# Weighting gathered messages in place, with one comparison for all one-hots, in the last stage of a graph kernel

**Profiler page.** The page is one execution under the profiler, slowest core; times in us unless marked ns, Lnnn a source line. Parts: engine busy times, 40 slices in busy tenths (PEclk is TensorE's granted clock), DMA queues, the critical chain, the costliest instruction groups (busy, mean ns, idle before and its releaser), DMA issues. The chain is left out here.

```text
span 6541.2 us, 72268 instructions
## 1 busy us (share of the span) xinstructions
PE 4735.5 (72%) x22204; PEld 3653.0 (56%) x22204; DVE 3685.8 (56%) x7463; ACT 2136.8 (33%) x5299; POOL 3501.3 (54%) x3736
## 2 busy tenths in 40 slices
PE   4664788888888888887899999994555554554554
PEld 3443566666666666665688888883444443444443
DVE  4554899999999999998444444442222222222222
ACT  2332444444444444443555555550000000000000
POOL 1212767667667676764000000006777777777776
PEclk8776888888888888888899999997777777777777
DMA  6323766666666666664444444444444444444443
GB/s 98 112 112 94 208 197 199 195 197 198 197 197 196 197 198 196 196 198 141 176 191 192 190 190 189 190 188 127 119 121 119 119 119 121 119 120 120 119 120 109
DMA packets 430887, 1043.50 MB, mean 160 GB/s; under 512 B 135537, under 2 KB 228121, under 8 KB 405417
## 3 DMA queue, kind: packets, MB, share of 16 engines
q0 software_dynamic: 237248, 726.98, 38.2%
q1 hardware_dynamic: 132464, 308.49, 12.5%
q10 hardware_dynamic: 60792, 3.40, 1.1%
HBM read 743.19 MB, written 295.32 MB: 159 GB/s over the span
## 5 line engine op out<-in xcount | busy, mean ns | idle before, releaser
L618 POOL DMA_INDIRECT kvg<-kv_rows,src_idx x1666 | 1697.6, 1019 | 754.6 <-issue 502.1
L1326 POOL DMA_INDIRECT msg_in<-msg_rows,msg_idx x1666 | 1585.7, 952 | 556.4 <-issue 507.2
L1382 PE MATMUL sum_ps_c<-msg_in,hot 128*128 128x256 f32 x3332 | 1015.7, 478 | 1043.0 <-DMA msg_in<-msg_rows,msg_idx 1043.0
L1382 PEld LDWEIGHTS sum_ps_c<-msg_in,hot 128*128 128x128 f32 x3332 | 814.8, 249 | 1243.9 <-issue 1087.3
L1344 DVE SCALAR_TENSOR_TENSOR result<-sums_c,x_in 128x256 f32<-128x256 f32 x119 | 50.6, 425 | 1595.5 <-ACT sums_c L1370 1595.5
L871 PE MATMUL qe_ps<-q_win,onehotT 128*128 128x256 bf16 x4998 | 833.1, 337 | 6.6 <-DVE kvg L640 6.6
L646 DVE TENSOR_REDUCE score<-kvg 128x112 f32<-128x3584 f32 x119 | 786.0, 6605 | 0.0
L882 PE MATMUL sum_ps<-kvg,onehot 128*128 128x264 f32 x3332 | 765.2, 388 | 3.6 <-DVE kvg L715 3.6
L1370 ACT COPY sums_c<-sum_ps_c 128x256 f32<-128x256 f32 x119 | 44.3, 372 | 2066.3 <-PE sum_ps_c L1388 2032.0
L871 PEld LDWEIGHTS qe_ps<-q_win,onehotT 128*128 128x128 bf16 x4998 | 574.2, 119 | 200.7 <-issue 40.0
L882 PEld LDWEIGHTS sum_ps<-kvg,onehot 128*128 128x128 f32 x3332 | 626.4, 191 | 105.4 <-DVE kvg L715 5.1
(11 more groups left out here) (183 smaller groups left out, 5783.9 us busy)
## 6 DMA issues: line engine op xcount, KB each, us to landing
msg_rows<-msg SPq DMA_DIRECT2D x196, 1024.0 KB, 4.1
kvg<-kv_rows,src_idx POOLq DMA_INDIRECT x1666, 4.0
msg_in<-msg_rows,msg_idx POOLq DMA_INDIRECT x1666, 2.8
kv_rows<-kv POOLq DMA_DIRECT2D x98, 256.0 KB, 2.3
q_win<-q_rows SPq DMA_DIRECT2D x119, 192.0 KB, 4.2
q_rows<-q POOLq DMA_DIRECT2D x98, 192.0 KB, 2.4
agg_rows<-sums SPq DMA_DIRECT2D x119, 132.0 KB
x_in<-x_rows SPq DMA_DIRECT2D x119, 128.0 KB, 2.3
```

The lines of the kernel that those rows point to most:

```text
L618: pool.indirect_dma_start(out=kv[u][:, t, 0:2 * D], out_offset=None, in_=kv_rows, in_offset=bass.IndirectOffsetOnAxis(ap=src_idx[:, i, t:t ...
L1326: pool.indirect_dma_start(out=msg[u][:, t, :], out_offset=None, in_=msg_rows, in_offset=bass.IndirectOffsetOnAxis(ap=msg_idx[:, i, t:t + 1 ...
L1382: last = nc.tensor.matmul(sum_ps[u][:, :], hot[u][:, t, :], msg[u][:, t, :], start=t == 0, stop=t == B - 1 and isinstance(i, int) and i == 0)
```

**Starting point.**

| what | value |
|---|---|
| median of 3 runs | 6542.9 us |
| the profiled execution, its span | 6542.78 us, 6541.2 us |
| busy over the span: PE, DVE, ACT, POOL | 72%, 56%, 33%, 54% |
| the stage of the change | 4432 to 6541 us of the span |
| busy in 5500 to 6000 us: PE, DVE, ACT, POOL | 249.98, 122.67, 10.42, 378.75 us |
| granted clock and DMA share there | 0.73, 0.42 |

**Task.**

```python
all_msg = jnp.einsum('nf,rfo->rno', h, weight)          # one message per node and relation
msg = all_msg[rel_type, src] * norm                     # norm: one weight per edge
all_gate = jnp.einsum('nf,rf->rn', h, gate_weight[..., 0])
msg = msg * jax.nn.sigmoid(all_gate[rel_type, src])[:, None]
agg = jax.ops.segment_sum(msg, dst, num_segments=n_nodes)   # dst is sorted
x = x + jax.nn.relu(agg)
```

**Modification.** All 14 `hot` matrices of a block come from one `tensor_tensor` comparison without weights. The weights go onto the messages, in place, by one `tensor_tensor` over 128 x 3584 elements, for which PE now waits instead of the DMAs. `msg_in` has four buffers, all else but `x1_in` has two. SyncE reads each block's first row once and keeps it in a register. The products stay f32.

```diff
-        msg = [sb(f"msg_in{u}", [P, B, D]) for u in range(RING)]
+        SLOTS = 4
+        msg = [sb(f"msg_in{u}", [P, B, D]) for u in range(SLOTS)]
+        hot = [sb(f"hot{u}", [P, B, P]) for u in range(2)]
...
         @block.gpsimd
         def _(pool):
-            def body(j, u):
-                i, _, _ = step(j, u)
-                wait(pool, sum_done, i - 2)
+            for i in range(BLOCKS):
+                u = i % SLOTS
+                wait(pool, sum_done, i - SLOTS + 1)
                 pool.nop(nofuse=True)
                 for t in range(B):
                     pool.indirect_dma_start(
...
         @block.vector
...
-                for t in range(B):
-                    last = nc.vector.tensor_scalar(hot[u][:, t, :], iota_row[:, :],
-                                                   local_flat[:, bass.ds(i * B + t, 1)],
-                                                   weight_flat[:, bass.ds(i * B + t, 1)], ALU.is_equal, ALU.mult)
-                last.then_inc(hot_got, 1)
...
+            def one_hots(i):
+                v = i % 2
+                wide = [P, B, P]
+                wait(dve, sum_done, i - 1)
+                nc.vector.tensor_tensor(hot[v][:, :, :], iota_row[:, :].unsqueeze(1).broadcast_to(wide),
+                                        low_local[:, i, :].unsqueeze(2).broadcast_to(wide), ALU.is_equal)
+                if i > 0:
+                    nc.vector.tensor_scalar(onward[v][:, :], iota_row[:, :], low_shift[:, i:i + 1], None,
+                                            ALU.is_equal)
+
+            def scaled(i):
+                u = i % SLOTS
+                dve.wait_ge(msg_here[u], 16 * B * (i // SLOTS + 1))
+                nc.vector.tensor_tensor(msg[u][:, :, :], msg[u][:, :, :],
+                                        weight[:, i, :].unsqueeze(2).broadcast_to([P, B, D]), ALU.mult
+                                        ).then_inc(scaled_got, 1)
...
+            for i in range(BLOCKS):
+                one_hots(i)
+                scaled(i)
+                if i > 0:
+                    finish(i - 1)
+            finish(LAST)
...
         @block.tensor
         def _(pe):
-                wait(pe, hot_got, i + 1)
-                wait(pe, sums_got, i - 2)
-                pe.wait_ge(msg_here[u], 16 * B * (j + 1))
+            for i in range(BLOCKS):
+                u, v = i % SLOTS, i % 2
+                pe.wait_ge(scaled_got, i + 1)
+                wait(pe, sums_got, i - 1)
```

More of the change, by code:

```diff
@@ L1275, in sem @@
             return ctx.enter_context(nc.semaphore(name))
-        msg = [sb(f"msg_in{u}", [P, B, D]) for u in range(RING)]
+        SLOTS = 4
+        msg = [sb(f"msg_in{u}", [P, B, D]) for u in range(SLOTS)]
+        hot = [sb(f"hot{u}", [P, B, P]) for u in range(2)]
         x1 = [sb(f"x1_in{u}", [P, D]) for u in range(RING)]
-        hot = [sb(f"hot{u}", [P, B, P]) for u in range(RING)]
-        onward = [sb(f"onward{u}", [P, P]) for u in range(RING)]
-        sums = [sb(f"sums_c{u}", [P, D]) for u in range(RING)]
@@ L1282, in collect @@
-        result = [sb(f"result{u}", [P, D]) for u in range(RING)]
-        sum_ps = [ctx.enter_context(nc.psum_tensor(f"sum_ps_c{u}", [P, D], F32)) for u in range(RING)]
-        msg_here = [sem(f"msg_here{u}") for u in range(RING)]
+        onward = [sb(f"onward{u}", [P, P]) for u in range(2)]
+        sums = [sb(f"sums_c{u}", [P, D]) for u in range(2)]
+        result = [sb(f"result{u}", [P, D]) for u in range(2)]
+        sum_ps = [ctx.enter_context(nc.psum_tensor(f"sum_ps_c{u}", [P, D], F32)) for u in range(2)]
@@ L1286, in collect @@
+        msg_here = [sem(f"msg_here{u}") for u in range(SLOTS)]
         x1_in = [sem(f"x1_landed{u}") for u in range(RING)]
-        out_done = [sem(f"out_done{u}") for u in range(RING)]
-        hot_got, onward_got = sem("hot_got_c"), sem("onward_got")
+        out_done = [sem(f"out_done{u}") for u in range(2)]
+        scaled_got = sem("scaled_got")
         sum_done, sums_got, result_got = sem("sum_done"), sem("sums_got_c"), sem("result_got")
         block = ctx.enter_context(nc.Block())
+        LAST = BLOCKS - 1
@@ L1292, in _, with load @@
         @block.sync
         def _(sp):
-            def store(i, j, u):
-                wait(sp, result_got, i + 1)
+            firsts = {}
+            def load(i):
+                u = i % RING
+                wait(sp, result_got, i - RING + 1)
                 sp.nop(nofuse=True)
[L1297 to L1302, removed]
@@ L1304, in body @@
-            def body(j, u):
-                i, _, _ = step(j, u)
-                wait(sp, result_got, i - 2)
-                sp.nop(nofuse=True)
[L1308 to L1315, removed]
@@ L1316, in _, with store @@
-            for u in range(RING):
-                sp.wait_ge(out_done[u], 16 * len(range(u, BLOCKS, RING)))
+                firsts[i] = sp.value_load(low_base[0:1, i:i + 1], min_val=0, max_val=N - P)
+                sp.dma_start(x1[u][:, :], x1_rows[bass.ds(firsts[i], P), :]).then_inc(x1_in[u], 16)
+            def store(i):
+                u = i % 2
+                wait(sp, out_done[1 - u], 16 * ((i + 1) // 2))
+                sp.wait_ge(result_got, i + 1)
+                sp.nop(nofuse=True)
+                sp.dma_start(out[bass.ds(firsts.pop(i), P), :], result[u][:, :]).then_inc(out_done[u], 16)
@@ L1319, in _ @@
+            load(0)
+            load(1)
+            for i in range(BLOCKS):
+                if i + 2 < BLOCKS:
+                    load(i + 2)
+                store(i)
+            for u in range(2):
+                sp.wait_ge(out_done[u], 16 * len(range(u, BLOCKS, 2)))
         @block.gpsimd
         def _(pool):
-            def body(j, u):
-                i, _, _ = step(j, u)
-                wait(pool, sum_done, i - 2)
+            for i in range(BLOCKS):
+                u = i % SLOTS
+                wait(pool, sum_done, i - SLOTS + 1)
@@ L1329, in body @@
                                                             axis=0)).then_inc(msg_here[u], 16)
-            rounds(pool, body, BLOCKS, RING)
         @block.vector
         def _(dve):
[L1335 to L1344, removed]
-                                               ALU.add).then_inc(result_got, 1)
@@ L1347, in body @@
-            def body(j, u):
-                i, _, _ = step(j, u)
-                wait(dve, sum_done, i - 2)
-                for t in range(B):
-                    last = nc.vector.tensor_scalar(hot[u][:, t, :], iota_row[:, :],
-                                                   local_flat[:, bass.ds(i * B + t, 1)],
-                                                   weight_flat[:, bass.ds(i * B + t, 1)], ALU.is_equal, ALU.mult)
-                last.then_inc(hot_got, 1)
[L1355 to L1359, removed]
@@ L1361, in _ @@
-            rounds(dve, body, BLOCKS, RING)
-            finish(BLOCKS - 1, (BLOCKS - 1) // RING, (BLOCKS - 1) % RING)
+            def one_hots(i):
[7 more added lines that the diff above has]
+                                            ALU.is_equal)
@@ new lines, in scaled, with finish @@
+            def scaled(i):
[4 more added lines that the diff above has]
+                                        ).then_inc(scaled_got, 1)
+            def finish(i):
+                u, v = i % RING, i % 2
+                dve.wait_ge(sums_got, i + 1)
+                dve.wait_ge(x1_in[u], 16 * (i // RING + 1))
+                wait(dve, out_done[v], 16 * (i // 2))
+                nc.vector.scalar_tensor_tensor(result[v][:, :], sums[v][:, :], 0.0, x1[u][:, :], ALU.max,
+                                               ALU.add).then_inc(result_got, 1)
@@ L1364, in _ @@
+            for i in range(BLOCKS):
[4 more added lines that the diff above has]
+            finish(LAST)
         @block.scalar
         def _(act):
-            def body(j, u):
-                i, _, _ = step(j, u)
+            for i in range(BLOCKS):
+                v = i % 2
                 act.wait_ge(sum_done, i + 1)
-                wait(act, result_got, i - 2)
-                nc.scalar.copy(sums[u][:, :], sum_ps[u][:, :]).then_inc(sums_got, 1)
@@ L1372, in _ @@
-            rounds(act, body, BLOCKS, RING)
+                wait(act, result_got, i - 1)
+                nc.scalar.copy(sums[v][:, :], sum_ps[v][:, :]).then_inc(sums_got, 1)
         @block.tensor
         def _(pe):
-            def body(j, u):
-                i, _, _ = step(j, u)
-                wait(pe, hot_got, i + 1)
-                wait(pe, sums_got, i - 2)
-                pe.wait_ge(msg_here[u], 16 * B * (j + 1))
-                for t in range(B):
[L1382 to L1388, removed]
+            for i in range(BLOCKS):
+                u, v = i % SLOTS, i % 2
+                pe.wait_ge(scaled_got, i + 1)
+                wait(pe, sums_got, i - 1)
+                for t in range(B):
+                    last = nc.tensor.matmul(sum_ps[v][:, :], hot[v][:, t, :], msg[u][:, t, :], start=t == 0,
```

(5 more changed lines are left out.)

**Effect.** New time over old: 1.0676, so slower.

The changed kernel takes 6985.55 us (median of 8 runs, 6981.88 to 6987.83) against 6542.72 us before (8 runs). The ratio is 1.0676, 95% interval 1.0664 to 1.0688: 442.8 us slower.

A forecast was written before the change was run, and what follows sets the result against it. The prediction took GpSimd's gathers to bound the changed stage. It added 484 us of held-up gathers and 4 us for the last weighting to 6542.9 us, giving about 7030 us, range 6900 to 7120 us.

The forecast's parts named there:

- GpSimd's gathers bound the stage; a fourth buffer and less VectorE work bring nothing: Changed stage: 14 gathers take 17.5 us per block, PE's products some 8.2 us; buffer and shorter VectorE job gain nothing alone.
- A gather that starts under an instruction with two SBUF inputs waits for its end: Changed stage: long VectorE instructions with both inputs in on-chip memory hold up gathers, as attention-stage gathers of 1.22 and 1.70 us.
- It is the end that counts, not a share of the time: Attention stage: held-up gathers end about 0.95 us after the next boundary between two products; the changed stage should behave alike.
- 4.1 us lost per block, 484 us in all: Changed stage, 118 blocks: 3.0 us lost under each weighting, about 1.1 us under each comparison.
- Products of 1.02 us for 1024 elements, the measure for both: Attention-stage products, used to size the weighting at about 3.6 to 3.8 us and the comparison at about 1.9 us.
- The base: Whole kernel before the change: 6542.9 us, to which the forecast added its losses.
- About 4 us more at the end, for the last weighting: Last block of the changed stage: no gathers follow, but its 3.8 us weighting stands ahead of its products, adding 4 us.

**Why the prediction was right, and which size was off.**

The main cause: the change put two long VectorE instructions with both inputs in SBUF, the on-chip memory of the message buffers, beside the gathers that GpSimd issues without a pause, and in every block one gather waited under each of them until it ended. Each gather takes 0.95 us undisturbed. The one under the 3.89 us weighting took 3.73 us, the one under the 2.02 us comparison 1.96 us: 3.79 us per block, 447 us in 118 blocks, against 442.8 us measured. Moving one input of each into PSUM, the memory that TensorE writes its sums to, with both instructions as long as before, brought the time from 6985.6 to 6533.3 us, and in the profile of that kernel no gather took over 0.987 us.

Point by point:

- *GpSimd's gathers bound the stage; a fourth buffer and less VectorE work bring nothing.* Right as to the bound and the buffers. Its idle time was 556.4 us before and 557.2 after, all but 49.2 us of it in 0.3 us gaps between gathers, none of it for a buffer. The step's wording was off in one thing: VectorE's work in the stage didn't become shorter, it rose from 508.9 to 756.5 us. That cost nothing by itself: with one operand of each in PSUM the instructions were as long, and the kernel took 6533.3 us.
- *A gather that starts under an instruction with two SBUF inputs waits for its end.* Right, and this was read from another stage of the kernel before, where gathers under products with two such inputs took 1.22 and 1.70 us. The Trainium skill states the rule on the page "SBUF — State Buffer", section "Who interferes with whom": a VectorE instruction with two SBUF inputs contends with a GpSimd instruction that reads SBUF, and one with at most one such input, outside the 2-port modes, doesn't. By that rule, the traces agree: the gather, which takes its row numbers from SBUF, took 3.73 us under the weighting with two SBUF inputs and 0.95 us with one of them in PSUM. The same section tells of a probe where a tensor_tensor did not stall a DMA; for these indirect gathers the measurement says otherwise, and it decides. Which part of a gather's work is held up, no run here shows.
- *It is the end that counts, not a share of the time.* Right. With half the weighting (2.02 us) the gather under it took 1.90 us, and with the weighting in 14 short instructions, longer in all (4.82 us), the gathers under it in the block shown took 0.95 to 1.04 us.
- *4.1 us lost per block, 484 us in all.* The mechanism held; this term was mis-sized. It measured 3.79 us. The weighting was taken to start 3.07 us after the block's last gather was issued, which was when PE had started on the messages; VectorE started after 2.76 us. And a gather ends 0.82 to 0.83 us, not 0.95, after the instruction over it. Against that, the instructions were longer than forecast (3.89 against 3.6 to 3.8, 2.02 against 1.9 us). So 2.78 us instead of 3.0 was lost under the weighting and 1.01 instead of 1.1 under the comparison.
- *Products of 1.02 us for 1024 elements, the measure for both.* Misread. The row was of four products in a run, named by the first one's shape; they were of two shapes, and 1.02 us was a quarter of the run's 4.09 us. The groups of that line (L715 of the kernel before) by shape:

```profile
L715 DVE TENSOR_TENSOR kvg<-kvg 128x1024 f32<-128x1024 f32 x238 | 289.8, 1218 | 0.5 <-ACT kvg L807 0.5
L715 DVE TENSOR_TENSOR kvg<-kvg 128x768 f32<-128x768 f32 x238 | 226.4, 951 | 0.0
```

These give (1218 - 951) / 256 = 1.043 ns per element over a fixed 150 ns, and so 3.89 us for 3584 elements and 2.02 us for 1792, as measured. With the boundaries where they really lay, the gathers there also ended 0.82 us after a product's end, not 0.95. The two misreadings pulled the sum in opposite directions and nearly cancelled, which is luck.
- *The base.* A small term was left out: gathers were held up in the kernel before too. The mean was 952 ns at a median of 946, 10 us over 1666 gathers. About 3 us of them came from the 0.42 us final sum with two SBUF inputs. About 7 us came from the 14 one-hot instructions, which have one tensor input each, with two numbers per partition beside it: of 341 gathers that started under them 127 took over 0.96 us, at most 1.07. Two of them, at L1326, under the one-hots, at L1351:

```profile
6501.57 3.67 DVE L1351 TENSOR_SCALAR hot<-iota_row,low_local,weight 128x128 f32<-128x128 f32 x14
...
6503.55 0.98 POOL L1326 DMA_INDIRECT msg_in<-msg_rows,msg_idx  x1 [0.30 <-issue]
6504.83 1.04 POOL L1326 DMA_INDIRECT msg_in<-msg_rows,msg_idx  x1 [0.30 <-issue]
```

So two SBUF inputs aren't the only thing that holds a gather up; what it is in the one-hots, no run here shows. The new kernel has no such one-hots, and its final sum sits directly behind the weighting, where the waiting gather has its turn.
- *About 4 us more at the end, for the last weighting.* Right in size: behind the last gather stood 17.3 us before and 20.6 us after.
- The forecast was 7030 us, and 6985.6 us was measured. Of the 44 us between them some 37 are the mis-sized stall (0.31 us in 118 blocks) and some 10 the stalls of the kernel before, which went away; the stage's start, 3.4 us later than before, took a little back.

**What to carry to other kernels.**

Before merging many small VectorE instructions into one long one, look at what GpSimd does meanwhile: if it issues gathers back to back and bounds the stage, count the instruction's inputs in SBUF, and find the rows where a gather starts under one like it. The price of a merged instruction is its length, less the time from its start to the next gather's, less some 0.12 us, once per block (3.89 - 0.99 - 0.12 = 2.78 us here). Three ways out were measured: with a small reused operand of each long instruction kept in PSUM nothing was lost (6533.3 us); with the weighting alone cut into 14 short instructions the gathers that started under them lost about 0.1 us each (6671.2 instead of 6985.6 us); and the 14 one-hot instructions of the kernel before, with one tensor input each, left the mean gather at 0.952 us.

**What the runs showed of the hardware that was not expected.**

- A gather was held up only in its beginning. One issued 0.26 us before the weighting started took 0.95 us with the weighting running over the rest of it; in the kernel before, one issued 0.04 us ahead of the final sum took 0.94 us as well. One released by the weighting's end needed 0.83 us more, and why not the full 0.95, no run here shows.
- The stall leaves no idle time in the profile. The waiting gather counts as busy: GpSimd's busy time in the stage rose by 438.2 us, with the same instructions and the same idle time. A rise of the mean (952 to 1215 ns) at an unchanged median (946 ns) gave it away.
- The position of the instructions to each other nearly repeats from block to block, so the loss does too. When the stall under the weighting was taken away, the one under the comparison grew from 1.01 to 1.32 us, as the gather then started earlier under it; with the weighting in 14 pieces it was 0.68 us.
- Reading one operand from PSUM instead of SBUF cost VectorE nothing for these shapes: 3.89 us for 128 x 3584 and 2.02 us for 128 x 1792, either way.
